# A fused WKV scan and top-2 expert layer: constants on ScalarE's queue, fronts of the next tiles moved ahead of the down groups, two low parts on GpSimd

**Trace summary.** How to read it: one execution, slowest core, us unless ns; L and a number is a source line. 1 busy time by engine, 2 the same in 40 slices (tenths; PEclk the granted TensorE clock), 3 DMA queues, 4 the chain that set the end, 5 groups by cost and what they waited for, 6 DMA issues and landing times.

```text
span 100.2 us, 1367 instructions; the slowest of 8 cores (99.2 to 100.2 us)
## 1 busy us (share of the span) xinstructions
PE 84.4 (84%) x435; PEld 65.0 (65%) x435; DVE 67.2 (67%) x167; ACT 59.7 (60%) x118; POOL 13.5 (13%) x32
## 2 busy tenths in 40 slices
PE   0099986899986997689999697999996989999960
PEld 0079985779973552289975234999652369998840
DVE  5633999789799987076997875489937643733220
ACT  5098685996939600916369593483999993341100
POOL 3100101840020004000100210023000233200000
PEclk9999999999999999999999999999999999999999
DMA  2999999979206830003000000201930059970002
GB/s 95 148 302 282 295 343 333 351 221 204 43 0 147 254 125 0 0 0 111 0 0 0 0 0 0 87 17 37 199 79 0 0 118 199 262 162 2 0 0 105
DMA packets 3452, 11.32 MB, mean 113 GB/s; under 512 B 411, under 2 KB 566, under 8 KB 3446
## 3 DMA queue, kind: packets, MB, share of 16 engines
q1 hardware_dynamic: 2834, 8.09, 26.3%
q0 software_dynamic: 576, 3.15, 15.5%
q10 hardware_dynamic: 36, 0.01, 0.0%
HBM read 7.04 MB, written 1.05 MB: 81 GB/s over the span
## 4 chain that ended last, share of the span: by engine, by line
PE 47%; DVE 25%; ACT 12%; issue 6%; DMA 4%; POOL 3%; SPq 0%; DVEq 0%; ACTq 0%; POOLq 0%
PE down_ps L288 8%; PE down_ps L295 7%; PE down_ps L303 7%; PE up_ps L344 6%; PE front_ps L233 4%; DVE nd L683 4%; DMA sm<-smalls 4%; DVE xs L712 3%; DVE bn L717 3%; DVE recip L704 3%; PE hT_ps L317 3%; POOL rs L905 2%; DVE nd L702 2%; DVE nd L706 2%; ACT nd L450 2%
## 5 line engine op out<-in xcount | busy, mean ns | idle before, releaser
L344 PE MATMUL up_ps<-wu_raw,h_all 128*128 128x512 f32 x54 | 25.1, 592 | 0.0
L228 PE MATMUL up_ps<-sm 128*128 128x128 f32 x90 | 11.7, 290 | 4.8 <-DMA sm<-smalls 4.8
L228 PEld LDWEIGHTS up_ps<-sm 128*128 128x128 f32 x90 | 11.3, 205 | 4.8 <-DMA sm<-smalls 4.8
L344 PEld LDWEIGHTS up_ps<-wu_raw,h_all 128*128 128x128 f32 x54 | 9.6, 190 | 7.3 <-issue 7.2
L288 PE MATMUL down_ps<-wd_hi,n_hi 128*128 128x384 f32 (+1 forms) x48 | 11.1, 353 | 1.5 <-ACT n_hi L469 1.3
L303 PE MATMUL down_ps<-wd_lo,n_hi 128*128 128x384 f32 (+1 forms) x48 | 11.4, 345 | 0.0
L683 DVE TENSOR_TENSOR_SCAN nd<-decay_row,nd 128x516 f32<-128x516 f32 x8 | 9.8, 1230 | 2.0 <-ACT nd L450 1.7
L480 ACT ACTIVATE act_h<-down_ps 128x384 f32<-128x384 f32 x12 | 5.9, 492 | 8.8 <-DVE lg L742 6.1
L288 PEld LDWEIGHTS down_ps<-wd_hi,n_hi 128*128 128x128 f32 x48 | 8.3, 188 | 3.7 <-issue 3.7
L295 PE MATMUL down_ps<-wd_hi,n_lo 128*128 128x384 f32 (+1 forms) x48 | 10.5, 340 | 0.0
L295 PEld LDWEIGHTS down_ps<-wd_hi,n_lo 128*128 128x128 f32 x48 | 8.5, 188 | 0.0
(11 more groups left out here) (96 smaller groups left out, 139.8 us busy)
## 6 DMA issues: line engine op xcount, KB each, us to landing
wu_raw<-w_up SPq DMA_DIRECT2D x3, 768.0 KB, 13.3
wu_lo<-wu_raw POOLq DMA_DIRECT2D x3, 768.0 KB, 6.9
wd_raw<-w_down SPq DMA_DIRECT2D x2, 768.0 KB, 10.4
xs<-x SPq DMA_DIRECT2D x4, 256.0 KB, 5.5
cv<-ctx SPq DMA_DIRECT2D x4, 256.0 KB, 5.8
out<-xs SPq DMA_DIRECT2D x4, 256.0 KB, 2.6
wd_raw<-w_down SPq DMA_DIRECT2D x1, 784.0 KB, 7.6
wd_lo<-wd_raw POOLq DMA_DIRECT2D x1, 768.0 KB, 6.2
```

The source lines that it names most:

```text
L228: nc.tensor.matmul(up_ps[:, 0:P], ident, ident, start=True, stop=True)
L344: mm = nc.tensor.matmul(up_ps[:, :], h_all[:, i, :], wu_raw[:, i, :], start=(i == 0), stop=(i == NH - 1))
```

**Timings so far.**

| what | before |
| --- | --- |
| median of 3 runs | 101.72 us (101.5 to 101.78) |
| the profiled execution, its own time | 102.01 us |
| its span | 100.2 us (cores 99.2 to 100.2) |
| TensorE matmul busy | 84.4 us, 84% |
| VectorE busy | 67.2 us, 67% |
| ScalarE busy | 59.7 us, 60% |
| GpSimd busy | 13.5 us |
| chain that ended last: TensorE, VectorE, ScalarE, GpSimd | 47%, 25%, 12%, 3% |
| DMA | 11.32 MB, mean 113 GB/s |

**Reference program.**

```python
...
x = x + jnp.tanh(g_xattn[0]) * _wkv(time_decay, time_first, _layernorm(x), ctx_2048)
# _wkv: y_t = (e1 * aa + e2 * v_t) / (e1 * bb + e2), a decaying running sum over the rows
#       of a sequence, channel by channel, with k = _layernorm(x), v = ctx_2048
n = _layernorm(x)
logits = n @ gate_w.T                       # 8 experts
rw, sel = top_k(softmax(logits), 2); rw = rw / rw.sum()      # scattered into combine
h = gelu(einsum('td,ebd->teb', n, wd) + bd) * combine        # 8 x 128 columns
out = einsum('teb,edb->td', h, wu) + combine @ bu + gelu(n @ ws_d.T + bs_d) @ ws_u.T + bs_u
x = x + jnp.tanh(g_ffn[0]) * out
```

**Modification.**

- The small constants `sm` are loaded by ScalarE's queue, at the same time as x(0) by the other; x(2) is loaded before the last two groups of down weights, the up bias after them.
- TensorE: eight warm-up matmuls instead of four ahead of the first transposes, which go half by half. The front transposes of tile t+2 stand between the up matmuls of tile t (for tiles 2 and 3); before, they stood between down groups 0 and 1 of the tile ahead.
- ScalarE: exp_k(t+2) and the table load behind it come before shares_copy and h_out(t, 2), not after; the scan's copies come before norm_hi; the second scaling of tile 0 is done on ScalarE, three pieces of 128 columns; the placing of the down bias goes to GpSimd, the up bias's high part behind the first GELU table load.
- VectorE: the first half-scan of tiles 2 and 3 stands between norm and norm_lo; the bn_stats of x are done one tile earlier; parts 0 and 1 of wd_lo of group 0 go to GpSimd, parts 2 and 3 come after weigh_ctx(1).
- GpSimd: those two subtractions stand ahead of rstd2(0); the up bias's low part comes after share_parts(0) and the weighing of ctx(2).

```diff
 SPLIT_UP = 3
+Y_AFTER, NORM_AFTER = [6, 5, 5], [9, 8, 8]
 EPS = 1e-5
...
             load_x(0)
-            sp.dma_start(sm[:, :], smalls).then_inc(small_in, 16)
             load_ctx(0)
             load_x(1)
             load_ctx(1)
             sp.dma_start(bd_raw[:, :], bias_down).then_inc(bd_in, 16)
             load_down(0)
+            load_x(2)
+            load_down(2)
+            load_down(1)
             sp.dma_start(bu_raw[:, :], bias_up).then_inc(bu_in, 16)
-            load_down(2)
-            load_x(2)
-            load_down(1)
             load_ctx(2)
...
                     front_part(0, half, 1)
-                for half in range(2):
                     pe.wait_ge(pv_done, half + 1)
                     front_part(0, half, 0).then_inc(pT_done, 1)
 
-            def transpose_front(t, half):
-
-                pe.wait_ge(nd_done, NC * (t - 1) + 2 * half + 2)
+            def transpose_front(t):
+
                 pe.wait_ge(pv_done, parts_to(t))
-                front_part(t, half, 1)
-                front_part(t, half, 0).then_inc(pT_done, 1)
+                for half in range(2):
+                    pe.wait_ge(nd_done, NC * (t - 1) + 2 * half + 2)
+                    front_part(t, half, 1)
+                    front_part(t, half, 0).then_inc(pT_done, 1)
 
...
                         transpose_h(t, 0)
-                    if t == 0 and g < NG - 1:
-                        pe.wait_ge(wd_lo_done, NC * g + c + 1)
+                    if t == 0 and g == 0 and c < 2:
+                        pe.wait_ge(wd_lo_pool_done, c + 1)
+                    elif t == 0 and g < NG - 1:
+                        pe.wait_ge(wd_lo_done, NC * g + c - 1)
                     elif t == 0 and c == 0:
...
             pe.wait_ge(small_in, 16)
-            keep_warm(4)
+            keep_warm(8)
             transpose_first()
...
             down_low(0, 0)
-            transpose_front(1, 0)
-            transpose_front(1, 1)
+            transpose_front(1)
             down_low(0, 1)
             down_high(0, 2)
             down_low(0, 2)
             transpose_h(0, 1)
-            for i in range(PER_G):
-                up_plain(0, i)
-            transpose_shares(0)
-            transpose_h(0, 2)
-            up_plain(0, 3)
-            up_plain(0, 4)
-            transpose_y(1)
-            for i in range(5, 8):
-                up_plain(0, i)
-            transpose_normed(1)
-            up_plain(0, 8)
-            for t in range(1, NT):
-                for g in range(NG):
-                    if g == 1 and t + 1 < NT:
-                        transpose_front(t + 1, 0)
-                        transpose_front(t + 1, 1)
-                    down_high(t, g)
-                    down_low(t, g)
-                transpose_h(t, 1)
+            for t in range(NT):
+                if t >= 1:
+                    for g in range(NG):
+                        down_high(t, g)
+                        down_low(t, g)
+                    transpose_h(t, 1)
                 if t < SPLIT_UP:
                     for i in range(PER_G):
                         up_plain(t, i)
                     transpose_shares(t)
                     transpose_h(t, 2)
-                    up_plain(t, 3)
-                    up_plain(t, 4)
+                    for i in range(3, Y_AFTER[t]):
+                        up_plain(t, i)
                     transpose_y(t + 1)
-                    for i in range(5, 8):
+                    up_plain(t, Y_AFTER[t])
+                    if t + 2 < NT:
+                        transpose_front(t + 2)
+                    for i in range(Y_AFTER[t] + 1, NORM_AFTER[t]):
                         up_plain(t, i)
                     transpose_normed(t + 1)
-                    up_plain(t, 8)
+                    for i in range(NORM_AFTER[t], NH):
+                        up_plain(t, i)
                 else:
                     up(t, 0)
                     transpose_shares(t)
                     transpose_h(t, 2)
-                    if t + 1 < NT:
-                        transpose_y(t + 1)
                     up(t, 1)
-                    if t + 1 < NT:
-                        transpose_normed(t + 1)
                     up(t, 2)
...
 
-            def place_bias(k, half, ready):
-                act.wait_ge(ready, 1)
-                nc.scalar.dma_start(bd[k:k + 1, NE:].rearrange("o (n b) -> o n b", b=BOT).bitcast(F32),
-                                    half[:, :].bitcast(F32)).then_inc(bd_done, 16)
+            def scale_h(t, g):
+                j = NG * t + g
+                act.wait_ge(gelu_done, j + 1)
+                act.wait_ge(gate_step, GS * t + GS)
+                for i in range(PER_G):
+                    e = PER_G * g + i
+                    last = nc.scalar.activation(act_h[:, g, i, :], act_h[:, g, i, :], ACT.Copy,
+                                                scale=share[:, t, e:e + 1])
+                last.then_inc(scale_act_done, 1)
 
...
 
+            nc.scalar.dma_start(sm[:, :], smalls).then_inc(small_in, 16)
             nc.scalar.preload_act_table_set(EXP_TANH)
             act.wait_ge(small_in, 16)
             nc.scalar.activation(th2[:, :], sm[:, O_GX:O_GX + 2], ACT.Tanh).then_inc(tanh_done, 1)
             nc.scalar.preload_act_table_set(LN_EXP)
+            nc.scalar.activation(rate[:, :], sm[:, O_TD:O_TD + NC], ACT.Exp).then_inc(decay_step, 1)
+            act.wait_ge(decay_step, 1)
+            nc.scalar.activation(decay[:, :], rate[:, :], ACT.Exp, scale=-1.0).then_inc(decay_step, 1)
             exp_k(0)
-            nc.scalar.activation(rate[:, :], sm[:, O_TD:O_TD + NC], ACT.Exp).then_inc(decay_step, 1)
             act.wait_ge(u_split, 2)
             nc.scalar.activation(s_old[:, :], s_old[:, :], ACT.Exp, scale=-1.0).then_inc(scales_done, 1)
-            act.wait_ge(decay_step, 1)
-            nc.scalar.activation(decay[:, :], rate[:, :], ACT.Exp, scale=-1.0).then_inc(decay_step, 1)
             nc.scalar.activation(s_new[:, :], s_new[:, :], ACT.Exp).then_inc(scales_done, 1)
...
             down_high(0, 1)
-            act.wait_ge(bd_zero, 1)
-            place_bias(0, bd_hi, bd_hi_done)
-            place_bias(1, bd_lo, bd_lo_done)
-            act.wait_ge(bu_in, 16)
-            act.wait_ge(bu_zero, 1)
-            nc.scalar.activation(bu[0:KB, :], bu_raw[:, :], ACT.Copy).then_inc(bu_hi_done, 1)
             down_high(2, 0)
...
             nc.scalar.preload_act_table_set(GELU_TANH)
+            act.wait_ge(bu_in, 16)
+            act.wait_ge(bu_zero, 1)
+            nc.scalar.activation(bu[0:KB, :], bu_raw[:, :], ACT.Copy).then_inc(bu_hi_done, 1)
             scan_copy(1, 0)
             scan_copy(1, 1)
             gelu(0, 0)
             gate_tanh(0)
             gelu(0, 1)
+            scale_h(0, 1)
             h_out(0, 0)
             gelu(0, 2)
             nc.scalar.preload_act_table_set(LN_EXP)
             h_out(0, 1)
             reciprocals(1, 0)
             reciprocals(1, 1)
+            exp_k(2)
+            nc.scalar.preload_act_table_set(GELU_TANH)
             shares_copy(0)
             h_out(0, 2)
-            exp_k(2)
-            nc.scalar.preload_act_table_set(GELU_TANH)
+            scan_copy(2, 0)
+            scan_copy(2, 1)
             norm_hi(1)
             gelu(1, 0)
             gate_tanh(1)
-            scan_copy(2, 0)
-            scan_copy(2, 1)
             gelu(1, 1)
+            up_high(0)
             h_out(1, 0)
             gelu(1, 2)
             nc.scalar.preload_act_table_set(LN_EXP)
             h_out(1, 1)
             reciprocals(2, 0)
             reciprocals(2, 1)
-            up_high(0)
+            exp_k(3)
+            nc.scalar.preload_act_table_set(GELU_TANH)
             shares_copy(1)
             h_out(1, 2)
-            exp_k(3)
-            nc.scalar.preload_act_table_set(GELU_TANH)
             up_negate(0)
+            scan_copy(3, 0)
+            scan_copy(3, 1)
             norm_hi(2)
             up_high(1)
             up_negate(1)
             up_high(2)
             gelu(2, 0)
             gate_tanh(2)
-            scan_copy(3, 0)
-            scan_copy(3, 1)
             up_negate(2)
             gelu(2, 1)
+            up_high(3)
             h_out(2, 0)
-            up_high(3)
             gelu(2, 2)
             nc.scalar.preload_act_table_set(LN_EXP)
             h_out(2, 1)
             reciprocals(3, 0)
             reciprocals(3, 1)
+            nc.scalar.preload_act_table_set(GELU_TANH)
             up_negate(3)
             shares_copy(2)
             h_out(2, 2)
-            nc.scalar.preload_act_table_set(GELU_TANH)
             up_high(4)
             up_negate(4)
             up_high(5)
             up_negate(5)
+            norm_hi(3)
             for i in range(6, NH):
                 up_high(i)
-            norm_hi(3)
             for i in range(6, NH):
...
             shift1(0)
-            dve.wait_ge(tanh_done, 1)
-            for k, f in enumerate((-1.0, 0.5)):
```

(88 more changed lines are left out.)

**Estimate beforehand.** A chain from each tile's transposed normalized rows to ScalarE's next n_hi, not one engine, was taken as the bound. 1.65 + 1.75 + 0.3 - 1.2 = 2.5 us gave 99.2 us from 101.7, range 98.0 to 100.8.

**Effect.** The kernel now needs 1.1% less time.

| | before | after |
| --- | --- | --- |
| median of 20 runs each | 101.75 us | 100.68 us (ratio 0.9892, 95% interval 0.9872 to 0.9912) |
| the profiled execution, its own time | 102.01 us | 100.94 us |
| its span, slowest core | 100.2 us | 98.8 us |
| last write of xs starts, slowest core | 96.93 us | 95.50 us |

The kernel became 1.1% faster, less than half of what was forecast, and under the 2% from which a run counts as faster: it falls under "same", which had been given 0.05. Of the page of the changed kernel: span, busy times, and the granted clock in 40 slices of 2.5 us.

What follows compares the result with a forecast made beforehand.

Steps and rivals of the forecast that it cites:

- same: Whole kernel: the case of a time change under the 2% from which a run counts as faster; chance 0.05.
- Exp of tile 2 and its table load out of the way of n_hi of tile 1: Between transposed normed and norm_hi of tile 1: moving both ahead of shares_copy lets n_hi start up to 1.65 us earlier.
- Front transposes out of the down groups and the merge out from between the quotients: Tiles 1 and 2: transposes move into the residual and norm wait, gaining 1.75 us; tile 2's merge some 0.3 us more.
- The first tile: Stage 0: longer warm-up and later low parts, routing and second tile's scan were charged 1.2 us in all.
- The 0.9 us within the tile: First tile: low parts after weigh_ctx(1) start routing and the second scan some 0.7 us later; ScalarE scaling recovers only part.
- the 0.3 us for the start: Ahead of the first transposes: net loss some 0.3 us from eight warm-up pairs, after reordered transposes and earlier constants.
- The warm-ups: Ahead of the first transposes: sixteen records may take up to 4.1 us, ending near 8.5 instead of 6.9.
- The constants: At the start: constants come earlier and, with the reordered transposes, take back most of the warm-up loss, leaving some 0.3 us.
- The strongest way to the other side: Ahead of rstd2(0): GpSimd's subtractions take 3 us or more, stage 0 loses over 3.5, time 102.3 us; slower had 0.07.

**Why the prediction was wrong.**

The forecast was 99.2 us (98.0 to 100.8), and 100.68 was measured: inside the range and on the faster side, but the gain was 1.07 us where 2.5 was forecast. The main cause: the work between tiles gave 3.23 us, more than the 2.8 us that the forecast comes to there, and two edits at the very start took much of it back. With both put back, and nothing else, the kernel took 98.81 us. With four warm-up pairs instead of eight it took 99.67 us; with the constants on the sync engine's queue 99.65 us, or 99.55 over the three runs that are compared. The changed kernel itself took 100.44 us when it was run once more, on another chip, where the kernel before took 101.77 us against 101.8 us beside the other three. So each of the two is worth some 0.8 to 0.9 us, and both 1.6 us.

- **Exp of tile 2 and its table load out of the way of n_hi of tile 1, up to 1.65 us.** Right. Made alone in the kernel before it shortened the step from 21.60 to 20.01 us, and the kernel took 100.36 us: as good as the whole change.
- **Front transposes out of the down groups and the merge out from between the quotients, 1.75 + 0.3 us for tiles 1 and 2.** Right in size: the steps fell by 1.09 and 1.23 us, 2.32 in all. The chains of the two kernels show where: the front transposes of 0.87 and 0.88 us are gone from the down groups, and in the step from tile 1 to tile 2 also 0.28 us of the merge from between the quotients. In the step to tile 3 the rest, 0.35 us, is something else, which the forecast had not named: a high part of the up weights that ScalarE made ahead of the last GELU. This rests on the traces; no run undid these edits singly.
- **The first tile, 1.2 us charged in all, 0.3 of it for the start.** The 0.9 us within the tile was near: the step lost 0.68 us against the run with the early exp alone. The router's result is read 0.91 us later after n_hi, of which 0.43 us are left when y is transposed; the other 0.26 us the forecast had not seen: in this step the wait for the norm does not quite hold the front transposes and up matmuls placed in it. The step that failed is the 0.3 us for the start. It was mis-sized: 1.38 us on the latest core in the trace (n_hi of tile 0 at 22.07 instead of 20.69), 1.52 in its second trace. Between the two latest cores the 1.38 us are 0.36 for the later landing of the constants, 1.42 from there to the first transposes, 0.14 behind the first scan and 0.01 ahead of it, less 0.55 that the transposes half by half and their pace give back.
  - *The warm-ups.* The prediction had them "end near 8.5 instead of 6.9" and then let "the reordered transposes and the earlier constants take most of it back". The reordering gave back 0.39 us (3.23 us from exp to the first scan before, 2.84 with four pairs in the changed order), but the transposes began 1.44 to 1.74 us after exp did, where 0.65 would do, and in cores 1, 3, 5 and 6 they still ran at the early pace (a record each 0.21 us, later each 0.11).
  - *The constants.* "Earlier" was the wrong word, and it matters most, since on the latest core of either kernel the chain begins with their landing, not with that of x(0). Issued at the same time as x(0), from the other queue, they landed at a median of 4.51 us (4.12 before), and x(0) at 4.32 instead of 3.72. The Trainium skill, DMA: Bandwidth & Descriptors, section "Queues, rings and completion order", says that both queues have their rings on the same 16 DMA engines, which take turns between them; the traces agree: x(0), alone in front on one queue, lands 0.6 us earlier than beside 73 KB of constants from the other.
  - *An edit at which the forecast did not look.* The two small activations on ScalarE that make the decay now stand ahead of exp. Where exp waits for the constants, it started 1.50 us after their landing in the kernel before (4.82 to 6.32) and starts 1.84 us after it now (4.85 to 6.69, on a core where x(0) had landed at 4.03). It is hidden behind eight warm-up pairs; no run undid it.
- **Nothing charged outside the span.** The bias placed by GpSimd instead of ScalarE added 0.37 us between span and time; with it back on ScalarE alone the kernel took 99.93 us instead of 100.44, the other 0.15 us being a difference of spans.
- **The strongest way to the other side, GpSimd late for the reciprocal root.** It did not happen: the two subtractions took 2.12 us and ended 0.22 us before VectorE had the variance plus epsilon ready.
- **The clock.** In 5 of the 17 compared runs of the changed kernel two neighbouring cores had a mean granted clock of 0.97, and their median was 101.01 us against 100.44 for the other 12. In the trace with it two cores were granted 0.81 in the last tile, which is neither 1.2 nor 2.4 GHz but between, and lost 1.39 us there. It moves the median by some 0.2 us. None of the 23 compared runs of the six experiments had it, the changed kernel's four among them, though one that is not compared did; its link to the change is open. The Trainium skill, TensorE: Matmul & The Clock Gate, Part 1, tells of a limiter that takes a whole die to 13/16, 0.812; the level agrees with the 0.81 of this trace, the whole die does not: cores 6 and 7 of the same die kept 1.00.

The sum, in the terms of the latest core: -3.23 between the tiles, +1.38 at the start, +0.37 outside the span and +0.2 of clock are -1.3 us, against the measured -1.07. That the time still fell inside the range is owed to its width and not to the working: the start was charged at 0.3 us, the time outside the span and the clock at nothing. A kernel with the bias on ScalarE as well as both edits at the start put back was not run; by these numbers it would take some 98.4 us, an estimate.

**What to carry to other kernels.**

A gain on each of several later steps is real, and is still handed back by a few tenths ahead of the first; read the first microseconds, from landing to first use, core by core, since the latest core is the time. Warm-up work is free only as long as it ends before the operand of the work behind it is ready: compare its end, at the pace of the start, with that time. A second DMA queue did not help here: the constants, issued 0.44 us earlier and from their own queue, landed at medians of 4.5 to 4.9 us instead of 3.8 to 4.1 behind x(0) on one queue, and x(0) landed later too. Ask of each load at the start which one the chain waits for, and look at where it lands and not at where it is issued.

**What the runs showed of the hardware that was not expected.**

- Two small transfers moved from ScalarE's to GpSimd's queue lengthened the time by 0.37 us outside the span of any core: 2.11 to 2.25 us in every run with four kernels, 1.75 to 1.87 in every run with the three that have them on ScalarE.
- At the start the profile gives a granted clock of 1.00 (4 to 8 us, core 5 of the changed kernel), while a warm-up record of 128 columns takes 0.24 to 0.26 us (sixteen in 3.79, eight in 2.07) and later 0.115 (52 in 5.97). The clock column does not show this difference; the pace of the records does.
- The constants, 73 KB, landed at medians of 3.8 to 4.1 us in the four traces in which they were issued second behind x(0) on one queue, and of 4.5 to 4.9 us in the four in which they had a queue of their own and were issued first.
- Two subtractions of 128 x 392 took GpSimd 2.12 us while VectorE worked, and VectorE 1.03 us in the kernel before.
- The spread of the cores is made in the first 10 us, by the landings and, in the changed kernel, by when the pace of the matmuls rises (3.01 to 3.77 us from exp to the first scan): from n_hi of tile 0 on, all eight cores took the same steps within 0.06 us, but for the granted clock.
